# Convolution stage: SyncE issues only the A loads; ScalarE issues the y stores and the v loads, in slots of seven

### Which function is being tuned?

```python
x = x + conv(ln(x))           # u * y @ Wo + bo, where
u = silu(xn @ Wu + bu)        # [64, 14, 14, 1024]
v = silu(xn @ Wv + bv)
a = rel_mlp(positions)        # one 27 x 27 kernel for each of the 1024 channels
# y[b, i, j, c] = sum over i', j' of a[i - i', j - j', c] * v[b, i', j', c]   (by FFT in the reference)
x = x + ffn(ln(x))            # Haar transform, fc1, gelu, fc2, inverse transform
```

### Which lines change?

SyncE keeps the A loads. ScalarE issues both other kinds: at the start of a chunk a slot of seven v transfers, and after its four copies the y stores of that same chunk. A v chunk is cut into three ranges of images (22, 21, 21) and two halves of the positions instead of six ranges of about 11 with both halves each, so that it takes 42 transfers instead of 84, of the same total size. The y store moves from two chunks later on SyncE to right behind the copies on ScalarE. The pieces of the first v chunk, which SyncE issues in the projection stage, stay as they were.

```diff
-MORE_PIECES = (0, 11, 22, 33, 44, 54, IMAGES)
+MORE_PIECES = (0, 22, 43, IMAGES)
...
-def load_v(q, env, j, s, piece, bounds=MORE_PIECES):
-    b0, b1 = bounds[piece:piece + 2]
-    for kh in range(2):
-        for p in range(ROWS_HALF):
-            row = (kh * ROWS_HALF + p) * SIDE
+def load_v(q, env, j, s, kh, b0, b1):
+    for p in range(ROWS_HALF):
+        row = (kh * ROWS_HALF + p) * SIDE
...
+    PIECES = [(kh, b0, b1) for b0, b1 in zip(MORE_PIECES[:-1], MORE_PIECES[1:]) for kh in range(2)]
...
         @block.sync
...
                 if not (first and n < 2):
                     sp.wait_ge(T_ready, n - 1)
                     load_A(sp, env, n, tt % 2)
-                if not (first and n < 2):
-                    sp.wait_ge(y_out, BANKS * (n - 1))
-                    store_y(n - 2, tt % 2)
-                if 1 <= tt < 1 + V_PIECES:
-                    if s == 0:
-                        if first:
-                            sp.wait_ge(v1_cleared, tt)
-                        load_v(sp, env, j, 1, tt - 1)
-                    elif not last:
-                        load_v(sp, env, j + 1, 0, tt - 1)
...
         @block.scalar
...
+                if 1 <= tt < 1 + V_PIECES:
+                    if s == 0:
+                        if first:
+                            act.wait_ge(v1_cleared, tt)
+                        load_v(act, env, j, 1, *PIECES[tt - 1])
+                    elif not last:
+                        load_v(act, env, j + 1, 0, *PIECES[tt - 1])
                 if not (first and n < 2):
                     act.wait_ge(y_stored[par], 32 * (TPV * j + TPV // 2 * s + tt // 2))
                 for qq in range(BANKS):
                     act.wait_ge(bank_ready, BANKS * n + qq + 1)
                     nc.scalar.copy(...).then_inc(y_out, 1)
+                act.wait_ge(y_out, BANKS * (n + 1))
+                store_y(n, par)
```

More of the change, by code:

```diff
@@ L420, in first_v @@
                     sp.wait_ge(v_stored[s], 16 * pairs_of(piece))
-                load_v(sp, env, 0, 0, piece, FIRST_PIECES)
+                for kh in range(2):
+                    load_v(sp, env, 0, 0, kh, *FIRST_PIECES[piece:piece + 2])
             b = d["L0_conv_bv"]
@@ L632, in load_xt @@
     sp.dma_start(env.xt[:, 0:nt, :], env.xt_dram[bass.ds(g * GT, nt)].rearrange("i p c -> p i c")).then_inc(env.xt_loaded, 16)
-def load_v(q, env, j, s, piece, bounds=MORE_PIECES):
-    b0, b1 = bounds[piece:piece + 2]
-    for kh in range(2):
-        for p in range(ROWS_HALF):
-            row = (kh * ROWS_HALF + p) * SIDE
-            src = env.v_dram.rearrange("(b q) c -> q b c", q=POS)[row:row + SIDE, b0:b1, bass.ds((2 * j + s) * VC, VC)]
-            q.dma_start(env.v[s][p * PAD:p * PAD + SIDE, kh, b0:b1, :], src).then_inc(env.v_loaded[s], 16)
+def load_v(q, env, j, s, kh, b0, b1):
+    for p in range(ROWS_HALF):
+        row = (kh * ROWS_HALF + p) * SIDE
+        src = env.v_dram.rearrange("(b q) c -> q b c", q=POS)[row:row + SIDE, b0:b1, bass.ds((2 * j + s) * VC, VC)]
+        q.dma_start(env.v[s][p * PAD:p * PAD + SIDE, kh, b0:b1, :], src).then_inc(env.v_loaded[s], 16)
 def load_A(sp, env, n, par):
@@ L670, in convolve @@
     BLOCKS = 4
-    PIECE_LOADS = 2 * ROWS_HALF * 16
+    PIECE_LOADS = ROWS_HALF * 16
+    FIRST_LOADS = 2 * (len(FIRST_PIECES) - 1)
+    PIECES = [(kh, b0, b1) for b0, b1 in zip(MORE_PIECES[:-1], MORE_PIECES[1:]) for kh in range(2)]
     with ExitStack() as ctx:
@@ L685, in _, with chunk @@
         def _(pool):
-            for piece in range(V_PIECES):
-                b0, b1 = MORE_PIECES[piece:piece + 2]
-                nc.gpsimd.memset(v1[0:VP, :, b0:b1, :], 0.0).then_inc(v1_cleared, 1)
+            for kh, b0, b1 in PIECES:
+                nc.gpsimd.memset(v1[0:VP, kh, b0:b1, :], 0.0).then_inc(v1_cleared, 1)
         @block.sync
         def _(sp):
[L692 to L697, removed]
+            def chunk(j, s, tt, first):
                 n = 2 * TPV * j + TPV * s + tt
@@ L701, in chunk @@
                     load_A(sp, env, n, tt % 2)
-                if not (first and n < 2):
-                    sp.wait_ge(y_out, BANKS * (n - 1))
-                    store_y(n - 2, tt % 2)
-                if 1 <= tt < 1 + V_PIECES:
-                    if s == 0:
-                        if first:
-                            sp.wait_ge(v1_cleared, tt)
-                        load_v(sp, env, j, 1, tt - 1)
-                    elif not last:
-                        load_v(sp, env, j + 1, 0, tt - 1)
             for s in range(2):
                 for tt in range(TPV):
-                    chunk(0, s, tt, True, False)
-            with sp.Fori(1, VCH // 2 - 1) as j:
+                    chunk(0, s, tt, True)
+            with sp.Fori(1, VCH // 2) as j:
                 for s in range(2):
                     for tt in range(TPV):
[L719 to L727, removed]
+                        chunk(j, s, tt, False)
         @block.vector
@@ L756, in chunk @@
                 if tt == 0:
-                    early = 0 if s else len(FIRST_PIECES) - 1 - V_PIECES
+                    early = 0 if s else FIRST_LOADS - V_PIECES
                     pe.wait_ge(v_loaded[s], PIECE_LOADS * (V_PIECES * (j + 1) + early))
@@ L783, in _, with store_y, chunk @@
         def _(act):
-            def chunk(j, s, tt, first):
+            def store_y(n, par):
+                for h in range(2):
+                    dst = env.y_dram.rearrange("(n h q) (b p) -> n h b q p", h=2, q=HQ, p=POS)[bass.ds(n, 1), h]
+                    act.dma_start(dst.rearrange("o b q p -> (o b) q p"), y[par][h * IMAGES:(h + 1) * IMAGES]).then_inc(y_stored[par], 16)
+            def chunk(j, s, tt, first, last):
                 n = 2 * TPV * j + TPV * s + tt
                 par = tt % 2
+                if 1 <= tt < 1 + V_PIECES:
[5 more added lines that the diff above has]
+                        load_v(act, env, j + 1, 0, *PIECES[tt - 1])
                 if not (first and n < 2):
@@ L792, in chunk @@
                                    ps[par * BANKS + qq][:, 0:2 * POS].rearrange("p (q n) -> p q n", q=2)).then_inc(y_out, 1)
+                act.wait_ge(y_out, BANKS * (n + 1))
+                store_y(n, par)
             for s in range(2):
                 for tt in range(TPV):
-                    chunk(0, s, tt, True)
-            with act.Fori(1, VCH // 2) as j:
+                    chunk(0, s, tt, True, False)
+            with act.Fori(1, VCH // 2 - 1) as j:
                 for s in range(2):
                     for tt in range(TPV):
-                        chunk(j, s, tt, False)
+                        chunk(j, s, tt, False, False)
+            for s in range(2):
+                for tt in range(TPV):
+                    chunk(VCH // 2 - 1, s, tt, False, True)
+            for s in range(2):
+                act.wait_ge(y_stored[s], 16 * CHUNKS)
 def groups(nc, d, env):
```

### What does the profiler show before the change?

How to read it: one execution, slowest core, us unless ns; L and a number is a source line. 1 busy time by engine, 2 the same in 40 slices (tenths; PEclk the granted TensorE clock), 3 DMA queues, 4 the chain that set the end, 5 groups by cost and what they waited for, 6 DMA issues and landing times.

```text
span 3294.7 us, 51262 instructions
## 1 busy us (share of the span) xinstructions
PE 2896.4 (88%) x17050; PEld 2447.8 (74%) x17050; DVE 1948.8 (59%) x3798; ACT 1012.0 (31%) x1901; POOL 346.1 (11%) x303
## 2 busy tenths in 40 slices
PE   8899999997655565667999999999999999999998
PEld 6678778786544444556788888888888888888888
DVE  3465565554453444455766676666676666766664
ACT  5233333332111111113243333343333433333433
POOL 2021010112000000000111111111111111111111
PEclk9999999998777777778999999999999999999997
DMA  3444645556887767786311212112212112122110
GB/s 121 160 156 174 180 181 171 193 187 146 166 168 158 157 155 156 158 168 191 107 65 65 99 67 86 67 64 75 91 64 89 64 64 99 67 81 72 64 63 22
DMA packets 299118, 385.13 MB, mean 117 GB/s; under 512 B 25474, under 2 KB 195202, under 8 KB 298251
## 3 DMA queue, kind: packets, MB, share of 16 engines
q1 hardware_dynamic: 270794, 306.75, 35.1%
q10 hardware_dynamic: 28224, 77.08, 6.1%
HBM read 221.20 MB, written 162.53 MB: 116 GB/s over the span
## 4 chain that ended last, share of the span: by engine, by line
PE 38%; DVE 10%; issue 3%; POOL 1%; ACT 1%; DMA 1%; DVEq 0%; ACTq 0%; POOLq 0%
PE work L977 19%; PE acc L977 10%; PE ffn L977 9%; DVE zh L1214 3%; DVE u L1211 2%; DVE s L1160 2%; DVE r L1156 2%; POOL s L946 1%; DVE zl L1216 1%; ACT u L1098 1%; PE ffn L1002 0%; DMA x<-w_scratch 0%; DVE r L1162 0%; DMA x<-in_L_conv_Wo 0%; DMA x<-in_fc_wT 0%
## 5 line engine op out<-in xcount | busy, mean ns | idle before, releaser
L740 DVE STREAM_TRANSPOSE T<-A 128x672 f32<-128x672 f32 x448 | 347.3, 842 | 384.9 <-DMA A<-rel_kernel 343.1
L1098 ACT ACTIVATE u<-work,bu 128x512 f32<-128x512 f32 (+1 forms) x200 | 136.1, 681 | 840.2 <-PE work L977 837.4
L768 PE MATMUL psB<-T,v_chunk 112*64 112x196 f32 x2048 | 233.4, 400 | 161.1 <-DVE T L740 156.7
L1246 DVE TENSOR_TENSOR hl<-hf,hh 128x256 fp32r<-128x256 f32 (+1 forms) x400 | 168.2, 421 | 326.1 <-ACT hh L1118 326.1
L768 PEld LDWEIGHTS psB<-T,v_chunk 112*64 112x64 f32 x2048 | 195.0, 201 | 199.5 <-issue 138.6
L768 PE MATMUL psB<-T,vB 112*64 112x196 f32 x2048 | 220.4, 384 | 125.3 <-DVE T L740 125.3
L977 PE MATMUL work<-xth,wu_hi 128*128 128x512 f32 (+1 forms) x800 | 313.2, 391 | 13.1 <-DVE xtl L1143 13.1
L977 PE MATMUL acc<-wo_hi,zh 128*128 128x512 f32 x784 | 314.4, 401 | 10.5 <-DVE zl L1216 10.4
L570 PE MATMUL psVA<-wv_hi,xthA 128*128 128x512 f32 x784 | 321.7, 410 | 0.0
L570 PE MATMUL psVA<-wv_lo,xthA 128*128 128x512 f32 x784 | 313.2, 400 | 0.0
L570 PE MATMUL psVA<-wv_hi,xtlA 128*128 128x512 f32 x784 | 313.1, 399 | 0.0
(11 more groups left out here) (133 smaller groups left out, 5701.7 us busy)
## 6 DMA issues: line engine op xcount, KB each, us to landing
v_scratch<-vA ACTq DMA_DIRECT2D x98, 512.0 KB, 2.6
y_scratch<-yB SPq DMA_DIRECT2D x128, 392.0 KB, 5.0
y<-y_scratch SPq DMA_DIRECT2D x192, 256.0 KB, 5.1
xA<-in_x SPq DMA_DIRECT2D x98, 256.0 KB, 2.7
xt_scratch<-xtA ACTq DMA_DIRECT2D x98, 256.0 KB, 2.0
xt<-xt_scratch SPq DMA_DIRECT2D x24, 1024.0 KB, 7.0
x<-in_x SPq DMA_DIRECT2D x24, 1024.0 KB, 5.0
out<-r SPq DMA_DIRECT2D x24, 1024.0 KB, 5.0
```

The source lines that it names most:

```text
L740: tr = nc.vector.transpose(turned[:, :, jj], windows)
L768: mm = nc.tensor.matmul(bank[h * IMAGES:(h + 1) * IMAGES, (q % 2) * POS:(q % 2 + 1) * POS], v[s][0:VP, kh, :, tt * CC + c], T[par][0:VP, c ...
L1098: nc.scalar.activation(u[:, m % 2, 0:n], work[m % 2][:, 0:n], ACT.Silu, bias=bu[:, m:m + 1]).then_inc(u_ready, 1)
L1246: nc.vector.tensor_tensor(hl[:, m % HR, 0:pairs], hf[:, m % 2, 0:pairs], hh[:, m % HR, 0:pairs].bitcast(F32), ALU.subtract).then_inc(hl_re ...
```

### What were the times without the change?

| what | value |
|---|---|
| median of three executions | 3294.27 us |
| profiled execution, its time and span | 3296.5 us, 3294.7 us |
| TensorE matmul busy, whole span | 2896.4 us (88%) |
| VectorE busy | 1948.8 us (59%) |
| ScalarE busy | 1012.0 us (31%) |
| transposes T from A, 448 of them | 842 ns each; idle before them 384.9 us, of it 343.1 us for A |
| copies of PSUM banks to y, 256 of them | 487 ns each; idle before them 612.8 us, of it 608.9 us for TensorE |
| y stores, as two transfers each chunk | 392 KB, 5.0 us from issue to landing |
| HBM traffic | 221.20 MB read, 162.53 MB written |

### What was predicted before the run?

It took the convolution to be bound by SyncE's instruction order: eight chunks fall from 92.6 to 73 us, times seven v chunks 137 us, taken as 130 for contention. Forecast 3165 us, between 3105 and 3235 us.

### What happened to the run time?

The edit saved 3.9% of the run time.

The kernel after takes 3164.93 us (median of four executions, 3161.3 to 3171.3) against 3295.64 us for the kernel before on the same chip. The ratio is 0.9606, 95% interval 0.958 to 0.9632: 131 us less. The forecast time was 3165 us; both ends of the difference behind it were mis-sized, and the gain was not split as it told.

The account below looks back on a forecast made before the run.

Parts of the forecast that it names:

- both ends of the difference: Convolution, time of eight chunks of a v load: 92.6 us before the change and 73 us after it.
- SyncE's order sets the pace before: Convolution before: SyncE issues fourteen v, four A and two y transfers, 12.1 us, and only then the next A load.
- The chunks of a v load: Convolution before: the eight chunks of one v chunk take 985.90 - 893.30 = 92.6 us.
- The gain comes from A no longer waiting behind v and y: Convolution after: A loads wait only for their buffer, transposes run ahead, eight chunks take 73 us instead of 92.6.
- ScalarE's round: Convolution after: seven v transfers 5.8 us, four copies 2.0, y stores 1.3, waits 0.5; 9.6 us, six making 58 us.
- The two chunks without v: Convolution after: the two of eight chunks that load no v follow TensorE at about 7.5 us each, 15 us.
- A late last v slot: Convolution after: a late last slot of v transfers can add a few microseconds, inside the margin.
- Transfers as a second limit: Convolution: eight chunks move about 12 MB, at about 203 GB/s at least 60 us, below ScalarE's 73 us.
- the 7 us that the prediction took off for contention: Whole convolution: gain of 7 x 19.5 = 137 us taken as 130 us for contention between the two queues.
- The way to a slower kernel: Convolution after: ScalarE slots cost 10 us, a chunk 13.8 us, eight 98 us, time about 3330 us; slower had chance 0.05.

### Why the time was right, and what on the way was not

The main cause of the faster kernel is a shorter issue round on the engine that sets the pace. Before, SyncE issued A, y and fourteen v transfers for each chunk one after the other, 13.3 us a round, and the transposes waited 343.1 us in all for A. With the v transfers of a chunk, its slot, cut to seven larger ones and nothing else changed, the round fell to 10.8 us and the kernel took 3209.71 us, 83 us less. The move to ScalarE brings the other 48 us of the measured 131 us. With the move made and fourteen transfers kept, the kernel took 3239.81 us, 53 us less, and the gain sat in the two chunks between the v loads (23.4 us instead of 30.1 us from the last slot to the next first one), not in the rounds themselves.

- **SyncE's order sets the pace before: right, but the length of its round is not its own.** The prediction read from the timeline that the next A goes out as soon as SyncE is done with v and y. With seven transfers the round and the kernel became shorter. But they also did with every transfer kept and only half of y's channels stored: fourteen v issues then took 7.4 us instead of 9.3 us, and the kernel 3197.70 us, 95 us less. The prediction took the issue times as they stood and did not ask what they depend on.
- **The chunks of a v load take 92.6 us for eight: mis-sized.** That was one group early in the convolution. The mean of six groups is 96.5 us, and of the last four 98.8 us. One group was taken for all.
- **The gain comes from A no longer waiting behind v and y: only a part.** The prediction put the whole difference down to the move and the slots together. It did not ask what slots of seven would do on SyncE, though its own terms, 5.8 us for the slot, 1.8 us for A and 1.3 us for y, give a round of 9 us there. Alone they made 83 of the 131 us. The transposes' wait for A did fall, to 54.7 us in the kernel after. But a kernel in which y was put back on SyncE, and the transposes waited 238.4 us for A, took 3181.28 us, only 16 us more than the kernel after.
- **ScalarE's round: the mechanism right, the size off.** Its parts are as told: the slot, four copies of 1.65 us together, the stores of 1.4 us, some waits. The slot was put at 5.8 us and measured 7.1 us on average, so a round is 10.9 us and not 9.6 us. The two chunks without v took 13 us (78.5 - 6 x 10.9) and not 15 us. So eight chunks are 78.5 us and not 73 us.
- **A late last v slot, put into the margin as a few microseconds: seen, and larger.** TensorE waited 8.1 to 12.1 us for v at six of the seven changes of the v chunk. The two chunks without v did not come out longer for it than forecast; what the waits cost was not measured.
- **Transfers as a second limit, about 12 MB and 60 us for eight chunks: wrong.** The y stores are two of 392 KB for each chunk, so eight chunks of y are 6.4 MB, A 2.4 MB and v 6.4 MB: 15.3 MB. At the rate that the prediction took, 203 GB/s, that is 75 us, above its 73 us for ScalarE. The kernel before showed as much, a busy share of 0.75 over 98.8 us being 74 us. The kernel after moved 15.4 MB in 78.6 us at a busy share of 0.99. With only half of y's channels stored it took 3123.51 us, 41 us less, and its slots 6.2 us instead of 7.1 us. So part of the slot's extra time is the transfers in flight holding up the issue.
- **Why the time came out all the same: by luck.** The two ends of the difference were 4 and 5.5 us too low. 96.5 - 78.5 = 18.0 us for eight chunks stands against 92.6 - 73 = 19.6 us. Two errors of one sign cancelled, and the 7 us that the prediction took off for contention took up most of the rest.
- **The way to a slower kernel**, slots of 10 us on ScalarE and 3330 us: slots of 9.4 us were measured with fourteen transfers on ScalarE. The round was then 13.0 us, hardly shorter than SyncE's, but the kernel was still 53 us faster than before. The prediction had put the round at 13.8 us and the two chunks without v at 15 us, which measured 10 us (88.3 - 6 x 13.0), and held the sum against 92.6 us, which measured 96.5 us.

Moving the issues to a second engine also did not make transfers faster by itself. The Trainium skill says in DMA: Bandwidth & Descriptors, section "Issuing engines are not separate DMA queues", that transfers of all issuing engines run on the same 16 transfer engines and that issuing from several engines only saves the issuing engine's time, usually small beside the transfer. By the first half the trace agrees: both kernels moved 15.4 MB for eight chunks, and the gain ended at a share of 0.99. For a single transfer it agrees with the second half too: two y stores took 1.3 us to issue, and each landed 5.0 us after its issue. Added up, the issues were not small: they filled nearly the whole 13.3 us round of SyncE.

What stays open is how transfers in flight hold up an issue. The first slot of the convolution goes out before any y store. There fourteen transfers of 11 images took 6.07 us on SyncE in the kernel before, and with SyncE issuing seven of 22 images these took 3.13 us (the two timelines, before and seven on SyncE):

```profile
802.12 6.07 SPq L642 DMA_DIRECT2D vB<-v_scratch  x14
...
802.29 3.13 SPq L641 DMA_DIRECT2D vB<-v_scratch  x7
```

That is 0.43 and 0.45 us for each transfer, so there the time went by their number and not by their size. Over the convolution the slots took 9.3 and 6.3 us on average, 3.2 us more in both. With half of y's channels stored, fourteen took 7.4 us, 1.3 us more. As an estimate, then, a slot's time is a price for each transfer and a hold-up that grows with the other bytes in flight. The first part rests on one slot in each kernel. The share of the transfer engines does not tell the slots apart: in 802 to 808 us it was already 0.77 and 0.82.

### What carries over to other kernels?

Before moving issues to another engine, work out what fewer and larger transfers do on the engine that has them now; here that was 83 of 131 us. Add up the bytes of a round from the KB in the list of issues and set them against the measured rate, since an order that is freed can run into the transfers next. Read a period from several rounds along the stage, and do not carry an issue time from a loaded stretch to a lighter one, or back.

### What did the runs show of the hardware that was not expected?

An issue of a transfer took between 0.32 and 1.75 us for the same instruction on 10 or 11 images. In the kernel before (v transfers into one of the two buffers; minimum, median and maximum ns, first and last start):

```profile
L642 SPq DMA_DIRECT2D vB<-v_scratch x336: 316/398/1745, 802.1 to 1451.6; - x168
```

Fourteen of the median would be 5.6 us, while the slots take 9.3 us: a few long issues make the difference. Halving the bytes of another kind of transfer, y, shortened the v slots by 1.9 us (9.3 to 7.4 us), with the transfer engines at a share of only 0.75 before. A share well under 1 thus did not mean here that transfers hold nobody up.

A on an issuing engine of its own did not land sooner: 5.7 us from issue to landing after, 3.0 us before, at shares of 0.99 and 0.75.
